# Router logits from centred rows, scaled when they leave PSUM; waits of scatters, tanh gate weights and two small products changed

## The edit

Logits are linear in the rows, so h3 @ wg = (1/deviation) * (centred rows @ wg) + shift @ wg. The change transposes and multiplies the centred rows, and applies 1/deviation and the precomputed `shift @ wg` when logits are read from PSUM.

- `norm3` is split: `centre3` (first pass, signals `h3_ready`, needs no `rstd_ready`) and `norm3` (second pass, now also waiting for PE's transposes, as it overwrites what they read). In the loop `centre3` stands at f = 1 and `norm3` behind `route_a` at f = 2.
- `route_a` reads the logits with one scalar_tensor_tensor per tile in place of one copy per group.
- The shift's logits: two transposes and an ACT copy (`shift_transposes`, `shiftT_evac`) at step 0, two products and a DVE copy (`shift_logits`, `shift_copy`) at step 2. A `warm(8)` there becomes `warm(6)`.
- Gate weights: ACT takes tanh of half the difference straight into the row's last column; one DVE operation gives the other weight, in place of three.
- The outer product loses its row of keys (1024 in place of 1152 elements), and the third `prefix` product reads the keys themselves.
- Scatters: seconds wait for no scatter; firsts of group q wait for the seconds of group q - 1. Semaphores `firsts_in`, `seconds_in[q]` take the place of `scattered`.
- An expert's row p*4+t now stands on partition p, so that one partition is loaded as one run of 2096 bytes (was four of 524), and the slot constants follow.
- The last wait of PE: `warm(36)` when seconds of group 3 have landed, `warm(16)` when those of group 4 have (was 20 at all seconds, 24 at all firsts).

```diff
+            def shiftT_evac():
+                act.wait_ge(shiftT_ps, 1)
+                a_.activation(h3T[:, 0:BATCH * P], ps[:, B_D, 0:BATCH * P], ACT.Copy).then_inc(shiftT_ready, 1)
...
             def scatters(q, which=(1, 0), j0=0, j1=BT):
                 t0, n = GROUPS[q]
                 pool.wait_ge(dest_ready, q + 1)
-                if q >= 1 and which[0] == 1:
-                    pool.wait_ge(scattered[1], 16 * t0)
                 for k in which:
+                    if k == 0 and q >= 1 and j0 == 0:
+                        pool.wait_ge(seconds_in[q - 1], 16 * GROUPS[q - 1][1])
                     for t in range(t0 + j0, t0 + min(n, j1)):
-                        scatter(k, t)
+                        scatter(k, t, firsts_in if k == 0 else seconds_in[q])
...
-            for k in range(2):
-                sp.wait_ge(scattered[k], 16 * TILES)
+            sp.wait_ge(firsts_in, 16 * TILES)
+            for q in range(NG):
+                sp.wait_ge(seconds_in[q], 16 * GROUPS[q][1])
...
-                sp.dma_start(rows(e), line[e * CAP:(e + 1) * CAP, :].rearrange("(t p) d -> p t d", p=P)) \
+                sp.dma_start(rows(e).rearrange("p t d -> p (t d)"), line[e * CAP:(e + 1) * CAP, :].rearrange("(p t) d -> p (t d)", p=P)) \
...
-                a_.activation(gt_[:, 0:n], gt_[:, 0:n], ACT.Exp).then_inc(route_exp, 1)
+                a_.activation(group(h3r, q)[:, :, D + 2], gt_[:, 0:n], ACT.Tanh, scale=0.5).then_inc(route_exp, 1)
...
+            def centre3(q):
+
+                t0, n = GROUPS[q]
+                dve.wait_ge(var_ready[2], q + 1)
+                for t in range(t0, t0 + n):
+                    last = v.scalar_tensor_tensor(h3[:, t, :], x_sb[:, t, :], mv[2][:, t, 0:1],
+                                                  modb[:, t0 // TPB, 2, :], ALU.subtract, ALU.mult)
+                last.then_inc(h3_ready, 1)
+
             def norm3(q):
 
                 t0, n = GROUPS[q]
-                b = t0 // TPB
                 dve.wait_ge(rstd_ready[2], q + 1)
+                dve.wait_ge(h3_ready, q + 1)
+                dve.wait_ge(h3T_ps, q + 1)
                 for t in range(t0, t0 + n):
-                    step(v.scalar_tensor_tensor(h3[:, t, :], x_sb[:, t, :], mv[2][:, t, 0:1], modb[:, b, 2, :],
-                                                ALU.subtract, ALU.mult))
-                after()
-                for t in range(t0, t0 + n):
-                    last = v.scalar_tensor_tensor(h3[:, t, :], h3[:, t, :], rstd[2][:, t:t + 1], modb[:, b, 1, :],
-                                                  ALU.mult, ALU.add)
-                last.then_inc(h3_ready, 1)
+                    step(v.scalar_tensor_tensor(h3[:, t, :], h3[:, t, :], rstd[2][:, t:t + 1],
+                                                modb[:, t0 // TPB, 1, :], ALU.mult, ALU.add))
...
-                step(v.tensor_copy(lg[:, 0:n], ps[:, route_bank(q), 0:n * E2].rearrange("p (t e) -> p t e", t=n)))
+                dve.wait_ge(rstd_ready[2], q + 1)
+                dve.wait_ge(shift_ready, 1)
+                t0 = GROUPS[q][0]
+                for j in range(n):
+                    step(v.scalar_tensor_tensor(lg[:, j, :], ps[:, route_bank(q), j * E2:(j + 1) * E2],
+                                                rstd[2][:, t0 + j:t0 + j + 1], shift_lg[:, t0 // TPB, :],
+                                                ALU.mult, ALU.add))
...
-                step(v.tensor_scalar(rs[:, 0:n], gt_[:, 0:n], 1.0, None, ALU.add))
-                after()
-                step(v.reciprocal(tail[:, :, D + 1], rs[:, 0:n]))
-                after()
-                step(v.scalar_tensor_tensor(tail[:, :, D + 2], gt_[:, 0:n], -1.0, tail[:, :, D + 1], ALU.add, ALU.mult))
+                step(v.tensor_scalar(tail[:, :, D + 1], tail[:, :, D + 2], -0.5, 0.5, ALU.mult, ALU.add))
...
-                mm(ps[:, B_M, 0:D], tri, kv_[:, 1024:CH]).then_inc(tail_ps, 1)
+                mm(ps[:, B_M, 0:D], tri, phi[:, blk % 2, j, D:2 * D]).then_inc(tail_ps, 1)
...
                     attention("pa")
                     if b == 0:
-                        warm(8, B_DN)
+                        shift_transposes()
+                        warm(6, B_DN)
...
-            pe.wait_ge(scattered[1], 16 * TILES)
-            warm(20)
-            pe.wait_ge(scattered[0], 16 * TILES)
-            warm(24)
+            pe.wait_ge(seconds_in[LAST], 16 * GROUPS[LAST][1])
+            warm(36)
+            pe.wait_ge(seconds_in[LAST + 1], 16 * GROUPS[LAST + 1][1])
+            warm(16)
```

More of the change, by code:

```diff
@@ L209, in block_kernel @@
                              "onehot_ready", "before_ready", "pos_ps", "dest_ready"))
-        scattered = [sem(f"scattered_{k}") for k in range(2)]
+        shiftT_ps, shiftT_ready, shift_ps, shift_ready = (
+            sem(n) for n in ("shiftT_ps", "shiftT_ready", "shift_ps", "shift_ready"))
+        firsts_in = sem("firsts_in")
+        seconds_in = [sem(f"seconds_in_{q}") for q in range(NG)]
         rows_in = [sem(f"rows_in_{e}") for e in range(E2)]
@@ L672, in _ @@
                     attended(s)
+                    if b == 0:
+                        shiftT_evac()
                     if live(b - 1):
@@ L1197, in _ @@
             stats3(LAST)
+            centre3(LAST)
             add_last(1, 0)
@@ L1440, in h3_transposes, with shift_transposes, shift_logits @@
                 last.then_inc(h3T_ps, 1)
+            def shift_transposes():
+                pe.wait_ge(modb_ready, 1)
+                claim(B_D, shiftT_ready, 1)
+                for b in range(BATCH):
+                    last = m.transpose(ps[:, B_D, b * P:(b + 1) * P], modb[:, b, 1, :], ident)
+                last.then_inc(shiftT_ps, 1)
+            def shift_logits():
+                pe.wait_ge(shiftT_ready, 1)
+                claim(B_D, shift_ready, 1)
+                for b in range(BATCH):
+                    last = mm(ps[:, B_D, b * E2:(b + 1) * E2], h3T[:, b * P:(b + 1) * P], s_sb[:, S_WG:S_WG + E2])
+                last.then_inc(shift_ps, 1)
             def route_logits(q):
@@ L1551, in _ @@
                 if f == 2:
+                    if b == 0:
+                        shift_logits()
                     if live(b + 1):
```

34 lines of the change are left out of this document (22 added, 12 removed).

## The program it belongs to

```
h = _layernorm(x, axis=-1) * (1 + cb) + sb
logits = tokens @ wg
gates = softmax(logits)
idx1 = argmax(gates);  idx2 = argmax(logits without idx1)
g1, g2 = gates at idx1, idx2, divided by their sum
loc1 = place of the token among the firsts of its expert
loc2 = place among the seconds, counted behind all firsts
kept where loc < C;  f1 = idx1 * C + loc1, f2 = idx2 * C + loc2
disp[f1] += token;  disp[f2] += token
eo = gelu(disp @ w_gate) @ w_down        (per expert)
out = g1 * eo[f1] + g2 * eo[f2]
x = x + gb * out
```

## Baseline

| what | us |
|---|---|
| median of three runs | 349.94 (347.46 to 351.23) |
| the profiled execution | 348.98 |
| its span, first to last instruction | 347.2 |
| PE, DVE, ACT, POOL busy in the span | 281.2, 225.8, 148.0, 125.2 |

### One profiled run, no edit

How to read it: one execution, slowest core, us unless ns; L and a number is a source line. 1 busy time by engine, 2 the same in 40 slices (tenths; PEclk the granted TensorE clock), 3 DMA queues, 4 the chain that set the end, 5 groups by cost and what they waited for, 6 DMA issues and landing times.

```text
span 347.2 us, 5129 instructions
## 1 busy us (share of the span) xinstructions
PE 281.2 (81%) x1710; PEld 221.4 (64%) x1710; DVE 225.8 (65%) x718; ACT 148.0 (43%) x282; POOL 125.2 (36%) x147
## 2 busy tenths in 40 slices
PE   2887778859599899989899889999722999999900
PEld 1454444446567688658678679889721788999900
DVE  2268999957959986599857464655881346555306
ACT  3544461457825347342644463747000355533200
POOL 4102391193100203411102155255767416546730
PEclk9999999996899999999999999999955899999965
DMA  7995003000210000000000001001111322221138
GB/s 235 403 387 234 3 1 121 0 2 0 70 54 0 0 2 1 3 1 0 2 0 2 1 17 46 2 16 49 39 36 50 94 64 76 73 66 39 54 109 283
DMA packets 14985, 22.88 MB, mean 66 GB/s; under 512 B 1904, under 2 KB 10224, under 8 KB 14320
## 3 DMA queue, kind: packets, MB, share of 16 engines
q1 hardware_dynamic: 12336, 17.26, 14.6%
q0 software_dynamic: 2048, 4.25, 3.7%
q10 hardware_dynamic: 576, 1.05, 0.9%
HBM read 13.02 MB, written 9.54 MB: 65 GB/s over the span
## 4 chain that ended last, share of the span: by engine, by line
PE 53%; DVE 18%; ACT 9%; issue 6%; DMA 6%; POOL 6%; SPq 1%; POOLq 0%; DVEq 0%; ACTq 0%
PE ps L1275 49%; DVE qp L887 2%; DVE nd L899 2%; DMA wide<-chosen 2%; DMA line<-h3r,dest_i 2%; DMA proj_sb<-in_proj 2%; POOL rstd L388 2%; POOL line L419 1%; DVE kv L878 1%; ACT xm L486 1%; DVE phi L860 1%; POOL phi L416 1%; DVE st L760 1%; ACT hid L617 1%; ACT xh L486 1%
## 5 line engine op out<-in xcount | busy, mean ns | idle before, releaser
L1275 PE MATMUL ps<-w_sb,hid 128*128 128x128 f32 x448 | 53.0, 276 | 0.7 <-DVE acc L976 0.7
L1275 PEld LDWEIGHTS ps<-w_sb,hid 128*128 128x128 f32 x448 | 52.0, 193 | 1.8 <-DVE acc L976 0.9
L617 ACT ACTIVATE hid<-ps,s_sb 128x512 f32<-128x512 f32 x56 | 37.6, 684 | 21.9 <-PE ps L1275 21.3
L1275 PE MATMUL ps<-kv,c_sb 128*128 128x512 f32 (+1 forms) x96 | 37.9, 504 | 2.6 <-DVE qp L887 2.4
L419 POOL DMA_INDIRECT line<-h3r,dest_i x32 | 31.4, 980 | 17.4 <-issue 7.9
L1275 PE MATMUL ps<-h2h,w1h 128*128 128x512 f32 x80 | 37.0, 462 | 0.5 <-ACT hid L617 0.2
L1275 PE MATMUL ps<-h2h,w1l 128*128 128x512 f32 x80 | 32.5, 406 | 0.0
L1275 PE MATMUL ps<-h2l,w1h 128*128 128x512 f32 x80 | 32.5, 406 | 0.0
L887 DVE TENSOR_TENSOR qp<-ps,phi 128x1024 f32<-128x1024 f32 x16 | 19.5, 1219 | 17.2 <-PE ps L1275 17.2
L1275 PEld LDWEIGHTS ps<-wd_sb,hid 128*128 128x128 f32 x256 | 29.7, 192 | 0.8 <-ACT hid L293 0.2
L1275 PE MATMUL ps<-wd_sb,hid 128*128 128x128 f32 x256 | 30.0, 275 | 0.0
(11 more groups left out here) (213 smaller groups left out, 557.3 us busy)
## 6 DMA issues: line engine op xcount, KB each, us to landing
line<-wuh SPq DMA_DIRECT2D x8, 262.0 KB, 13.0
phi<-line SPq DMA_DIRECT2D x8, 262.0 KB, 2.8
wd_sb<-in_w_down SPq DMA_DIRECT2D x1, 2048.0 KB, 12.6
chosen<-wuh SPq DMA_DIRECT2D x4, 512.0 KB, 11.2
wst<-in_w_up SPq DMA_DIRECT2D x2, 1024.0 KB, 5.0
x_sb<-in_x SPq DMA_DIRECT2D x4, 256.0 KB, 6.2
wst<-in_w SPq DMA_DIRECT2D x1, 1024.0 KB, 7.8
w_sb<-in_w SPq DMA_DIRECT2D x1, 1024.0 KB, 9.8
```

The source lines that it names most:

```text
L617: a_.activation(hidden(e, u % FC), ps[:, B_UP[u % 2], :], ACT.Silu, bias=s_sb[:, c:c + 1]).then_inc(hid_ready, 1)
L1275: return m.matmul(o, l, r, start=start, stop=stop)
```

## Timing with the edit

The kernel now needs 0.82% less time.

Before 349.35 us (median of 20 runs), after 346.48 (20 runs); the ratio is 0.9918, with a 95% interval of 0.9896 to 0.9939. So 2.9 us are gained, 0.8%. The forecast was 345.2 in a range of 343.2 to 348.2: the time lies in the range and the sign is right, but the gain is 2.9 and not 4.5, and so within 1% and not over it. The profiled execution of after took 346.53, its span 344.7 (before 348.98 and 347.2).

A forecast was written before the change was run, and what follows sets the result against it. Between first block and experts, engines mostly wait: group 4's late seconds, PE's products without use, expert rows. Terms -1.1 - 1.0 - 1.4 - 0.1 - 0.9 = -4.5 give 344.5 from 348.98, 345.4 from the median; taken 345.2, range 343.2 to 348.2.

The forecast's parts named there:

- Destinations of group 3: DVE work ahead of group 3's conversion shrinks or moves, so its destinations come earlier: -1.1 us (bounds -0.5 to -1.4).
- The wait for seconds: POOL's idle time before group 4's seconds falls from 1.30 to 0.30 as the wait moves to its firsts: -1.0 us.
- Products without use: Before the first expert, PE's products without use end before the rows arrive, so the 1.43 us delay goes: -1.4.
- rival 2: Clock falls in PE's gap before the first expert, losing 2.2 us: gain 2.3, time 347.4; chance 0.20.
- Loads of rows: Expert rows load in fewer, longer runs, which can win 0 to 0.3 us; taken as -0.1.
- The outer product: 128 fewer elements save 0.15 us each; six on the chain, five in the first five steps: -0.9 us.
- Shift logits: At step 1, PE's running sum of tile 1 comes about 0.5 us later, covered by 0.6 to spare: no cost.
- Rival 3: Clock falls at step 1; outweighs -4.5 from a 10.2 us stretch on; with 13 us, +1.4: 351.1; chance 0.04.
- The first block as a whole: The first block gains 0.9 us from the outer product, while the shift logits cost nothing there.
- Other moves: Scaling of groups 0 to 2 moves to f = 2 on DVE, and tanh needs no exp table: no cost.
- The signs it named: Shorter POOL idle times, last scatter some 3 us earlier, `addr` and transposes within 0.2, outer product about 1.2, full clock.

The follow-up runs named there:

- undo_wait: The changed kernel with the scatters' wait put back: a group's seconds wait for the previous group's seconds, its firsts for none. 347.09 us, ratio 0.9924.
- before_shift_alone: The kernel before plus only the shift's logits, result unread, with six products without use behind their transposes in place of eight at once. 350.47 us, ratio 1.0024.
- before_outer: The kernel before with only the outer product cut from 1152 to 1024 elements and the third running sum reading the keys. 349.15 us, ratio 0.9989.

## Looking back

### Why the prediction was right and wrong, step by step

- **Destinations of group 3, -1.1:** -1.04 from group 2's conversion to group 3's. Right in size and parts: the additions start 6.05 after group 2's conversion (6.37 before), -0.32 (-0.3 taken), and from there on some -0.5 from the scaling (-0.6), -0.4 from the weights (-0.4) and +0.2 from the logits (+0.2).
- **The wait for seconds, -1.0:** POOL's idle time went from 1.30 to 0.30, as said. But the step "those come 2.5 us later, when group 3's have landed" explains the 1.30 by a normal landing, and with a normal landing POOL would not have idled: `undo_wait` has the wait and no idle time. What held POOL was one late part of a landing beside a load of code, and something else in the change moved that load. In the changed code the wait costs nothing, so the right number is luck.
- **Products without use, -1.4:** right; rows and transposes meet within 0.06, and the stage of the last three terms gave -2.52 of -2.5. What came behind it, rival 2, came too: +1.23 in that stage, of which 1.0 to 1.1 go with the clock (5.19 and 5.10 with the idle time filled, 6.22 without). I gave it 0.20 and a price of 2.2, half of a stretch of 4.4 us; with the dips of after (0.76, 0.50, 0.88) the slow stretch was shorter. The argument against it, that the idle 2.00 before 27.89 cost nothing, was true of 2.00 and was used for up to 2.6.
- **Loads of rows, -0.1:** from SP's issue to `addr` 2.93 (was 3.00), so -0.07.
- **The outer product, -0.9:** mis-sized. -0.47 by the seventh; I counted five of the first steps and one later on the chain; of the first six, one is swallowed where DVE ends behind POOL, and one gains nothing. What the later ones gave is not told apart from the clock's spread.
- **Shift logits, 0:** this step failed as the code stands. It looked for the cover where DVE reads the running sum (0.6 to spare), and asked what is late in PE's queue. That cover was right where the clock held: in `before_shift_alone` DVE's weighting of tile 2 starts 16.52 after the first outer product, as before. It did not ask what the six products had done while they stood inside the idle time, nor what they would hold up where they stand now: the convolution, and through ACT POOL's subtraction, which pushes DVE. Filled, the edit costs nothing (41.37); as it is, the seventh is 0.54 late without a dip, and with one 0.87, or 0.95 against the filled version of the changed kernel. Rival 3 named the place, and put the point from which it decides at a stretch of 10 us; the dip lay within the slices from 28 to 34 and did not undo the rest.
- **The first block as a whole:** -0.16 in the profile of after, but -1.39, -0.22 and +0.36 in the three further profiles with the same code up to there, on average -0.35 where -0.9 was forecast. With the fill it is -2.13, -2.08 and -1.11; but `before_outer`, without the shift's logits, also has -2.13, so what the fill gave is the 0.95 by the seventh, and the rest of these figures is the spread between the seventh and the twelfth. As an estimate, then, some 0.5 of the gain went in the first block, a mean of four profiles that lie 1.75 apart, and 1.2 in the gap before the experts: 1.7, near the 1.6 by which 2.9 falls short of 4.5.
- **Other moves, 0:** right. From group 0's conversion to group 1's, and on to group 2's, both kernels take 30.6 and 13.3.
- **The signs it named:** POOL's idle times, the 0.2 between `addr` and the transposes, and the outer product at 1.22 came as said. The last scatter is issued 2.25 earlier and not 3, since the 0.9 of the first block is missing. And one sign of being wrong came: the slice from 272 to 274, behind the transposes, is at 0.50. The time of 346.48 lies just over the forecast's own 344.0 to 346.4; it is in the stated range because that was made wide enough to hold most of rival 2, whose dip came.

What stays open is why the clock held after 2.88 and once after 2.65. In three executions of the changed code the fall came at the same time (slices 28 to 30 at 0.68, 0.65 and 0.68), though PE had come back at 27.43, 27.35 and 28.21; so it does not follow PE's return by a fixed time. The Trainium skill ("TensorE: Matmul & The Clock Gate", section "What's actually happening") says that the chip's look at PE's activity runs freely and does not begin with the kernel, so that the same kernel runs a different number of its products at the slow clock from run to run; the spread of the first block agrees, but no run here set that phase.

### What to carry to other kernels

Products without use that stand inside an idle time are part of the schedule: when an edit moves or delays them, ask what clock the work behind them will have and what they now hold up, and try to fill the idle times of PE that precede work on the path (here worth 4.6 us by the ratios, 0.9918 to 0.9787, against 2.9 for the change itself). It pays only where PE ends the waits: behind the logits of groups 3 and 4 two fills gave nothing. When a wait seems to cost a landing, compare it with the landing's usual time first; if it is longer, look for what else used that queue. And where one profile's stages differ by a microsecond from execution to execution, compare stages between marks on either side of an edit, over several profiles, and look at the granted clock of the stages that differ.

### What the runs showed of the hardware

- A DVE operation with two inputs in SBUF that meets a POOL subtraction ends 0.25 us behind it, in nine profiles of nine: 0.65 to 1.21 in place of 0.39. A start of POOL that came 0.56 later made the outer products behind it 0.54 later, though nothing waits for POOL's result there.
- A scatter that a 16 KB load of instructions meets (one packet of 0.9 to 1.5 us) lands late: 3.1 to 4.0 us after its issue in fourteen profiles, where most take 2.3 to 2.4. In before it is one of the 16 parts that comes 1.7 us behind the others. No run moved the load by itself.
- The clock can fall when PE has already come back from an idle time: after `after`'s 2.50 us the slice from 268 to 270 is still at 1.00, and the next is at 0.76. At step 1 and ahead of the experts it fell so in seven of eight cases; in `undo_wait` it fell as PE came back (29.09; the slice from 28 to 29 is at 1.00, that from 29 to 30 at 0.52), and at step 8 of after inside an idle time of 4.15 (the window from 90.0 to 90.6 is at 0.62, PE comes back at 90.67).
